# Transposes of probabilities joined to those of queries and exponentials in a decoder layer; query product split nine to three

### Which function is being tuned?

```python
q = hidden_states @ Wq        # 8 x 128 tokens, 512 -> 32 heads of 128
k = hidden_states @ Wk        # 8 key/value heads, repeated 4 times
v = hidden_states @ Wv
qs  = softmax(q, axis=-1)                 # the "exponentials" of the kernel
ks_ = softmax(k, axis=-1)
gs  = log_sigmoid(k) / 16.0
o_lin = gla_scan(qs, ks_, v, gs)          # S = S * exp(g) + k v^T ; o = q S
y = sliding_window_attn(rope(q), rope(k), v)   # softmax of scores: the "probabilities"
o_ = 0.5 * y + 0.5 * o_lin
o = o_.astype(bfloat16).astype(float32) @ Wo
```

### What was edited?

On TensorE, the first part of the query product takes nine of its twelve products and the second part three (six and six before). The transposes of probabilities, which stood behind the second part, now stand ahead of it, right behind the transposes of queries and exponentials. ScalarE copies the transposed queries of item n-1 ahead of the query product of item n. VectorE multiplies the transposed exponentials with the decays and joins the probabilities ahead of taking the maximum of the query. GpSimd's order stays.

```diff
--- before.py
+++ after.py
@@ -596,7 +596,7 @@
             if n and part == 0:
                 pe.wait_ge(q_ok, n)
             hi, lo = of_token(b)
-            for c in (2 * part, 2 * part + 1):
+            for c in range(C - 1) if part == 0 else (C - 1,):
                 if b == 0:
                     pe.wait_ge(*split(NUMBER["q", k, c]))
                 pe.matmul(Qp[:, :], hi[c], wq_hi[k % 2][:, c, :], start=(c == 0), stop=False)
@@ -771,13 +771,13 @@
             if steps(n, 1):
                 transpose_q(n - 1)
                 transpose_qe(n - 1)
-            if steps(n, 0):
-                project_q(n, 1)
             if steps(n, 2):
                 if n == 2:
                     pe.wait_ge(router_ok, 1)
                     pe.wait_ge(pads_ok, 2)
                 transpose_p(n - 2)
+            if steps(n, 0):
+                project_q(n, 1)
             if w in (1, 2) and m_kv is not None:
                 project_kv(m_kv, w - 1, 0)
             if steps(n, 3):
@@ -1214,8 +1214,6 @@
             if m_kv is not None and m_kv < 2:
                 m_kv = None
             units = units_at(n) if n < N else []
-            if steps(n, 0):
-                copy_q(n)
             if w == 0 and m_dec is not None:
                 exp_dec(m_dec, 1)
             if w == 3 and m_turn is not None:
@@ -1223,6 +1221,7 @@
             if steps(n, 1):
                 copy_qrT(n - 1)
             if steps(n, 0):
+                copy_q(n)
                 exp_q(n)
             if n == N - 1:
                 rsqrt2(0)
@@ -1670,12 +1669,12 @@
         for n in range(1, N):
             w = n % HALF
             units = units_at(n) if n < N else []
-            if steps(n, 0):
-                max_q(n)
             if steps(n, 1):
                 decay_q(n - 1)
             if steps(n, 2):
                 join(n - 2)
+            if steps(n, 0):
+                max_q(n)
             if steps(n, 3):
                 residual(n - 3)
             if steps(n, 0):
```

### What does the profiler show before the change?

One profiled execution on the slowest core, in us unless ns is written; L12 is line 12 of the kernel. 1 busy time (PEld: TensorE's weight loads), 2 busy tenths in 40 slices (PEclk: granted clock), 3 DMA queues, 4 the chain that ended last, 5 costly groups with the idle time before them and its releaser, 6 DMA issues. The chain is left out here.

```text
span 858.7 us, 15560 instructions
## 1 busy us (share of the span) xinstructions
PE 828.0 (96%) x5032; PEld 683.5 (80%) x5032; DVE 654.8 (76%) x1284; ACT 521.3 (61%) x1376; POOL 561.1 (65%) x563
## 2 busy tenths in 40 slices
PE   6899999999999999999999999999999998899998
PEld 5888888888888888888888888888887874356666
DVE  7777777778777877787778777867777889888874
ACT  4656575657565656565656565656566544777672
POOL 4748676768585858586767676767677662655551
PEclk9999999999999999999999999999999999999999
DMA  9320011001100110011001100110001000000001
GB/s 285 108 87 26 26 37 37 26 25 38 39 26 25 38 38 26 26 37 38 25 25 39 37 26 25 40 36 25 27 25 38 14 0 1 1 1 14 25 15 48
DMA packets 26928, 31.69 MB, mean 37 GB/s; under 512 B 2640, under 2 KB 15440, under 8 KB 26848
## 3 DMA queue, kind: packets, MB, share of 16 engines
q1 hardware_dynamic: 26848, 30.69, 11.8%
HBM read 28.59 MB, written 2.10 MB: 36 GB/s over the span
## 5 line engine op out<-in xcount | busy, mean ns | idle before, releaser
L1896 POOL TENSOR_TENSOR qr<-qs,cst 128x512 f32<-128x512 f32 x64 | 83.1, 1299 | 144.3 <-ACT qs L1111 144.3
L1111 ACT ACTIVATE qs<-bank 128x512 f32<-128x512 f32 x64 | 38.3, 599 | 119.1 <-PE bank L604 119.1
L602 PE MATMUL bank<-wq_hi,hT_hi 128*128 128x512 f32 x256 | 109.7, 429 | 0.0
L1119 ACT ACTIVATE eq<-qs,qmx 128x128 f32<-128x128 f32 x256 | 99.8, 399 | 14.1 <-DVE qmx L1510 14.1
L671 PE MATMUL bank<-wo_hi,oF 128*128 128x512 f32 x256 | 104.0, 406 | 0.0
L604 PE MATMUL bank<-wq_hi,hT_lo 128*128 128x512 f32 x256 | 100.8, 394 | 0.0
L672 PE MATMUL bank<-wo_lo,oF 128*128 128x512 f32 x256 | 100.6, 393 | 0.0
L603 PE MATMUL bank<-wq_lo,hT_hi 128*128 128x512 f32 x256 | 99.9, 390 | 0.0
L1510 DVE TENSOR_REDUCE qmx<-qs 128x4 f32<-128x512 f32 x64 | 43.8, 684 | 72.6 <-ACT qs L1111 72.5
L1889 POOL TENSOR_TENSOR qswap<-qs,cst 128x256 f32<-128x256 f32 x128 | 91.7, 738 | 0.0
L563 PE MATMUL bank<-wkv_hi,hT_hi 128*128 128x256 f32 x256 | 86.7, 338 | 2.1 <-DVE hT_lo L1460 1.1
(11 more groups left out here) (232 smaller groups left out, 2325.0 us busy)
## 6 DMA issues: line engine op xcount, KB each, us to landing
raw<-in_Wq SPq DMA_DIRECT2D x32, 256.0 KB, 2.8
raw<-in_Wo SPq DMA_DIRECT2D x32, 256.0 KB, 2.7
xs<-in_x SPq DMA_DIRECT2D x8, 256.0 KB, 5.9
raw<-in_Wk SPq DMA_DIRECT2D x16, 128.0 KB, 2.4
raw<-in_Wv SPq DMA_DIRECT2D x16, 128.0 KB, 2.7
ctx_sb<-in_ctxT SPq DMA_DIRECT2D x4, 512.0 KB, 8.3
out_x<-fin SPq DMA_DIRECT2D x7, 256.0 KB, 2.0
raw<-in_AT SPq DMA_DIRECT2D x4, 256.0 KB, 2.6
```

What stands on the lines that cost most here:

```text
L602: pe.matmul(Qp[:, :], hi[c], wq_hi[k % 2][:, c, :], start=(c == 0), stop=False)
L1119: op = act.activation(eq[:, g, :], qs[:, g, :], ACT.Exp, bias=qmx[:, g:g + 1], accum_out=qsm[:, g:g + 1])
L1896: pool.tensor_tensor(qr[:, :, :], qs[:, :, :], table(K_COS, GRP), ALU.mult).then_inc(qrope_a, 1)
```

### How fast was the old version?

| | before |
|---|---|
| time, median of 3 (lowest to highest) | 863.3 us (862.58 to 863.52) |
| profiled execution, its own time | 860.61 us |
| its span in the trace | 858.7 us |
| TensorE matmul busy | 828.0 us (96%) |
| TensorE weight load busy | 683.5 us (80%) |
| VectorE busy | 654.8 us (76%) |
| GpSimd busy | 561.1 us (65%) |
| ScalarE busy | 521.3 us (61%) |

### Faster or slower?

New time over old: 1.0073, so slower.

The changed kernel is slower: 868.83 us (median; 867.98 to 869.95) beside 862.94 us for the kernel before, a ratio of 1.0073 with a 95% interval of 1.0052 to 1.0095. Its profiled execution has a span of 866.1 us (858.7 before).

What follows compares the result with a forecast made beforehand. TensorE was taken to bound the loop; removing a seam of about 0.01 us in 62 iterations saves 0.6 us, with no waits expected. Hence no measurable difference: 862.7 us, range 860.8 to 865.2.

Steps and rivals of the forecast that it cites:

- The moves in the orders of ScalarE and VectorE delay the maximum of the query, off TensorE's path.: On ScalarE and VectorE: the new orders only make the query's maximum later, costing TensorE nothing; no size given.
- TensorE is busy for all of 200 us, so it does not wait.: In the loop, 300 to 500 us: TensorE sets the pace, so only a shorter stream pays and only waits cost.
- The query product ends 0.44 us later in the iteration: On TensorE: the query product ends 0.44 us later, but its transposes start three products, 0.69 us, later.
- the vector engines keep their room: Between query product and its transposes: the 0.69 us later start of the transposes covers the product's 0.44 us delay.
- The probabilities, with "0.2 us" left.: On GpSimd: normalised probabilities come 0.65 us ahead of need; the query copy, 0.44 us later, leaves 0.2 us.
- The strongest way to the other side: GpSimd slips 0.5 us more in one iteration of four: sixteen waits of 0.3 us, 867.5 us; slower: 0.22.
- The place where products turn into transposes.: On TensorE, one seam per iteration goes: about 0.01 us each, 0.6 us over 62 iterations.

### Why was the prediction wrong: the orders were held to be free, and TensorE was read as never waiting?

**The main cause.** The kernel got 5.9 us slower (862.94 to 868.83 us), where no measurable difference was forecast. The new order on VectorE puts the query's maximum behind the multiplication with the decays and the joining of the probabilities, and makes 3.4 to 4.3 us of the loss: with that order put back alone the kernel took 864.61 us beside 862.16 us for the kernel before (3.4 us less of a loss), and its loop, from the first to the last product with the values (the mix), was 4.3 us shorter. TensorE's part alone (split and joining, both vector orders as before) costs 2.3 us (864.45 beside 862.16 us). ScalarE's order makes no difference that shows (864.61 and 864.45 us, VectorE's order put back in both). Inside TensorE's part the nine-to-three split is a gain of 1.6 us (alone 860.5 beside 862.07 us), so joining the transposes on top of it costs 3.9 us; without the split it costs 17.6 us (879.67 beside 862.07 us).

**"The moves in the orders of ScalarE and VectorE delay the maximum of the query, off TensorE's path."** This is the step that failed first. It looked at what the maximum feeds (exponentials, wanted an iteration later), and not at what stands behind it in VectorE's queue. In one iteration of each head, VectorE also has the weights' low parts and a group's decays to do. There the maximum starts 1.3 us later, the reciprocal finds the exponentials unfinished and holds VectorE for 0.64 us, the gate and then ScalarE's value copy come 0.53 us later, and TensorE's key/value product waits for the bank that this copy frees: the period, from one mix to the next, grows from 11.47 to 12.01 us. That the harm goes by this route was tested: with the maximum left late, but the gate put ahead of the weights' low parts, this period fell to 11.43 us, the loop by 3.95 us, and no weight load waited for a value copy. (That kernel took 862.4 us beside 862.16 us; some 1.5 us of its gain are a wait at the start that the kernel before has too.)

**TensorE is busy for all of 200 us, so it does not wait.** Wrong, and it hid the rest. The waits of the weight load in the kernel before have 21 of up to 0.5 us in which the decays' product waits for ScalarE's exponential. Matmul busy time shows none, as the modelled ends of the matmuls ahead and the stretched one behind (0.44 us instead of 0.36) cover them. The Trainium skill's page "Perfetto Trace Analysis", section "Identifying the Most-Contended Engine", calls matmul busy time a poor measure of how close TensorE is to its limit, and names the weight loads' share as one of two to take instead. The traces agree as far as they go: matmul was busy for 96% of the span in both kernels, where the weight load's share fell from 80% to 79%. The value copy, too, had been ready only 0.06 us ahead of the product that needs it; no wait showed, and no room was left.

**"The query product ends 0.44 us later in the iteration", and the vector engines keep their room.** For the transposes of the next iteration that held. It did not hold for the exponential of a group's third decay, which stands behind the query's exponentials on ScalarE. In the first iteration of a head ScalarE's copy of the query starts 0.33 us later after the iteration's first product, that exponential 0.29 us later, and TensorE's weight load waits 0.88 us for it where it waited 0.47. Timeline of the kernel before and of the changed kernel, in iteration 32:

```profile
381.60 0.54 ACT L1104 ACTIVATE dec<-bank 128x448 f32<-128x448 f32 x1
382.19 0.19 PEld L591 LDWEIGHTS bank<-ab,g_hi 128*128 128x128 f32 x1 [0.47 <-ACT dec L1104]
```

```profile
384.12 0.52 ACT L1104 ACTIVATE dec<-bank 128x448 f32<-128x448 f32 x1
384.70 0.19 PEld L591 LDWEIGHTS bank<-ab,g_hi 128*128 128x128 f32 x1 [0.88 <-ACT dec L1104]
```

The period grows by 0.33 us in six iterations, 2.0 us. With the split alone, where the query product is not later, it is 10.37 us (10.38 before). Taking that one wait away by another order on ScalarE did not help: the wait fell to 0.36 us, the transposes of probabilities then waited 0.39 us, and the period was 10.73 us, no shorter than the changed kernel's 10.71. So the joining causes these 0.33 us, but the way through the exponential is read from the traces and not shown by an experiment.

**The probabilities, with "0.2 us" left.** In the body of the loop that was right: they arrived in time in every iteration, with 0.17 us left at least. In the iteration that the prediction read, 0.55 us were left, as TensorE itself came late to it. The last nine iterations, where no more keys and values are prepared, are shorter (8.8 us on average before), and there the probabilities were late. Weight loads waited for them 4.5 us in all, not 1.8, in four places, not one. The strongest way to the other side named waits for probabilities, sixteen of 0.3 us in the body of the loop, and 867.5 us. None of those came; that its time lies 1.3 us from the measured one is luck.

**The place where products turn into transposes.** Saving it was forecast to bring 0.01 us an iteration, and there was as little: four transposes take 0.43 or 0.44 us, joined or alone, and the periods of the iterations with n modulo 4 = 3 are 10.88 us after where they were 10.89 before. There was nothing to gain by joining. The gain that was there, 0.11 us in every fourth iteration, came from moving three products ahead of a wait for a decay's exponential, which the prediction did not have.

### What carries over to other kernels?

An instruction moved back in an engine's fixed order has two bills: what it feeds, and everything that stands behind its consumer in every queue; follow both to the bound engine before calling it off the path. Read whether a matmul-bound loop waits from the weight loads, and what a wait costs from periods between equal steps, not from matmul busy time: here 200 of 200 us busy went with waits in every head, and a wait of 0.23 us was worth 0.10. Filling a wait by moving work ahead of it (1.6 us gained) is worth having alone; joining like instructions paid nothing, and made a result late and another wanted early.

### What did the runs show of the hardware?

GpSimd's normalising of the probabilities and VectorE's low part of the weights, both elementwise with their inputs in SBUF, aren't independent where they overlap: the one that starts second takes longer. Timeline of the kernel after, in iterations 32 and 33:

```profile
377.69 0.79 DVE L1467 TENSOR_TENSOR wkv_lo<-raw,wkv_hi 128x512 fp32r<-128x512 f32 x1
377.88 1.29 POOL L1909 TENSOR_TENSOR pw<-pw,srz 128x384 f32<-128x384 f32 x1
...
387.66 0.82 POOL L1909 TENSOR_TENSOR pw<-pw,srz 128x384 f32<-128x384 f32 x1
387.67 1.36 DVE L1467 TENSOR_TENSOR wkv_lo<-raw,wkv_hi 128x512 fp32r<-128x512 f32 x1
```

With VectorE 0.19 us ahead, GpSimd takes 1.29 us instead of 0.82; with GpSimd 0.01 us ahead, VectorE takes 1.36 instead of 0.79. What is added shrinks with the overlap: where GpSimd started 0.43 us ahead (12.21 and 12.64 us after the first product of iteration 33), VectorE's low part of the query weights took 0.94 us, and the next of the same kind 0.68. It does not hold for every pair: in the kernel before, a VectorE sum over 512 columns (a TENSOR_REDUCE at 388.04) took 0.67 us and GpSimd's product with the queries beside it (from 388.18) 1.30 us, no more than elsewhere.

The Trainium skill's page "SBUF — State Buffer", section "SBUF: two separate sides", has the two engines share a pair of ports as an exclusive lock, against a VectorE instruction with two inputs in SBUF among others, which the first to start keeps for its whole instruction. The four lines fit that rule: VectorE ended at 378.48, and GpSimd 0.69 us later, somewhat under its own 0.82 us. So a shift of a few tenths of a microsecond in when a queue arrives can turn into half a microsecond of delay on the other engine. That is what set the probabilities back when ScalarE's copy of the weights' high part was moved behind the third decay's exponential: they took 1.28 us, and TensorE waited 0.39 us for them.
